# Query weights loaded in two halves around the third chunk of x, and the first queries in two halves around its keys and values

## The edit

The load of WQ becomes two loads of 512 columns each, with a semaphore each; chunk 2 of x is loaded between them. TensorE does query blocks 0 to 3 of chunk 0, then the first scores and the keys and values of chunk 2, then query blocks 4 to 7, and only then the small products of the global rows. ScalarE and VectorE follow the same order.

```diff
 def work_turns():
-    for p in range(8):
+    for p in range(4):
         turn(("q", 0, p))
     keys_values(2)
+    for p in range(4, 8):
+        turn(("q", 0, p))
     keys_values(3)
...
 def sync_program(e):
-        e.wait_ge(s_wq, 16)
+        e.wait_ge(s_wq[0], 16)
         rope_chunk(2)
...
 def gpsimd_program(e):
+        def query_weights(half):
+            cols = slice(512 * half, 512 * (half + 1))
+            e.dma_start(WQ[:].rearrange("p (c n) -> p c n", n=1024)[:, :, cols],
+                        wq_d[:, cols].rearrange("(c p) n -> p c n", p=128)).then_inc(s_wq[half], 16)
...
-        rows_first(WQ[:], wq_d[:, :], 1024).then_inc(s_wq, 16)
+        query_weights(0)
         x_chunk(2)
+        query_weights(1)
         x_chunk(3)
...
 def tensor_program(e):
-        e.wait_ge(s_wq, 16)
+        e.wait_ge(s_wq[0], 16)
+        for p in range(4):
+            queries(0, p)
+        scores(0, 0)
+        scores(0, 1)
+        e.wait_ge(s_x[2], 16)
+        keys(2)
+        scores(0, 2)
+        scores(0, 3)
+        values(2)
+        scores(0, 4)
+        e.wait_ge(s_wq[1], 16)
+        for p in range(4, 8):
+            queries(0, p)
+        e.wait_ge(s_wq[1], 16)
         e.wait_ge(s_gs, 4)
         # small products of the global rows with WK, WQ and WV
...
-        for p in range(8):
-            queries(0, p)
-        scores(0, 0)
-        scores(0, 1)
-        e.wait_ge(s_x[2], 16)
-        keys(2)
-        scores(0, 2)
-        scores(0, 3)
-        values(2)
-        scores(0, 4)
         e.wait_ge(s_x[3], 16)
         keys(3)
         values(3)
...
 def scalar_program(e):
-        for p in range(8):
+        for p in range(4):
             raw_rows(4 + p, ("q", 0, p), BQS[:, p:p + 1], 0.125)
         score_exp(0, 0)
         score_exp(0, 1)
         raw_keys(2)
         for u in range(2, 5):
             score_exp(0, u)
+        for p in range(4, 8):
+            raw_rows(6 + p, ("q", 0, p), BQS[:, p:p + 1], 0.125)
         raw_keys(3)
...
 def vector_program(e):
+        for p in range(4):
+            first_query_rope(p)
+        keys_values(2)
+        for p in range(4, 8):
+            first_query_rope(p)
         # small steps on the global rows
...
-        for p in range(8):
-            first_query_rope(p)
         # VGZ, from the values of the global rows
-        keys_values(2)
         keys_values(3)
```

More of the change, by code:

```diff
@@ L321, in build_program @@
     s_gi = sem("position_index_landed")
-    s_wk, s_wv, s_wq, s_wo = sem("wk_landed"), sem("wv_landed"), sem("wq_landed"), sem("wo_landed")
+    s_wk, s_wv, s_wo = sem("wk_landed"), sem("wv_landed"), sem("wo_landed")
+    s_wq = [sem(f"wq_half_landed{i}") for i in range(2)]
     s_bvb = sem("bv_rows_landed")
@@ L928, in raw_keys @@
             for kc in range(2):
-                n = 2 * c + kc if c < 2 else 8 + 2 * c + kc
+                n = 2 * c + kc + (0, 0, 4, 8)[c]
                 raw_rows(n, ("k", kc, c), CF[:, C_BK + kc:C_BK + kc + 1], 1.0)
```

## The program it belongs to

```python
# one transformer layer; x is (8, 2048, 1024); 16 heads, 4 key/value groups of width 64
q, k, v = x @ Wq + bq, x @ Wk + bk, x @ Wv + bv        # q and k are rotated (rope)
mask = |i - j| <= 256  or  i global  or  j global       # 4 global positions
out = softmax(q k^T / 8 + mask) v                       # k, v shared by 4 heads
x = layernorm(x + out @ Wo + bo)
logits = x @ gate_w.T                                   # 8 experts, best 2 per token
x = layernorm(x + sum over the 2 chosen experts of w_e * (x @ expert_w[e].T))
```

## The kernel as it stood

| what | value |
|---|---|
| median of 3 runs | 656.11 us |
| the profiled execution's own time | 657.5 us |
| span of the profile's core (slowest of 8; 646.5 to 655.7) | 655.7 us |
| TensorE matmul busy | 480.7 us (73%) |
| VectorE, ScalarE, GpSimd busy | 362.7, 326.1, 275.9 us |
| chain that ended last | PE 41%, DVE 24%, ACT 12%, DMA 12%, of it the load of WQ 6% |
| the software queue (weights and x) | 44.87 MB, 42.1% of 16 engines |

### Its profile

The page is one execution under the profiler, slowest core; times in us unless marked ns, Lnnn a source line. Parts: engine busy times, 40 slices in busy tenths (PEclk is TensorE's granted clock), DMA queues, the critical chain, the costliest instruction groups (busy, mean ns, idle before and its releaser), DMA issues.

```text
span 655.7 us, 9080 instructions; the slowest of 8 cores (646.5 to 655.7 us)
## 1 busy us (share of the span) xinstructions
PE 480.7 (73%) x3164; PEld 227.4 (35%) x3164; DVE 362.7 (55%) x781; ACT 326.1 (50%) x467; POOL 275.9 (42%) x272
## 2 busy tenths in 40 slices
PE   0559988888999899998886472379999999960000
PEld 0235443333434343443332132245555555530000
DVE  5736865565998879995565146611111111107785
ACT  0002438875888677888996032012222222224687
POOL 7000206565776766766776011222222222108780
PEclk9987989998999899999999795579999999995555
DMA  8999524897585948382921994454444444416996
GB/s 116 155 177 166 112 66 50 99 109 84 93 101 125 102 110 172 51 105 89 175 83 48 264 294 145 142 197 140 137 142 129 128 142 138 109 64 184 276 323 241
DMA packets 37522, 91.61 MB, mean 140 GB/s; under 512 B 3408, under 2 KB 10964, under 8 KB 37096
## 3 DMA queue, kind: packets, MB, share of 16 engines
q0 software_dynamic: 16800, 44.87, 42.1%
q1 hardware_dynamic: 14440, 33.58, 14.7%
q10 hardware_dynamic: 6240, 12.58, 6.3%
HBM read 94.45 MB, written 35.39 MB: 198 GB/s over the span
## 4 chain that ended last, share of the span: by engine, by line
PE 41%; DVE 24%; ACT 12%; DMA 12%; POOL 5%; issue 4%; ACTq 2%; POOLq 0%; DVEq 0%
PE mp L858 21%; DMA WQ<-wq 6%; ACT ES L884 5%; DVE AT L1211 4%; PE wb L588 4%; PE pv L621 4%; DVE QP L1078 3%; PE mp_t L841 3%; ACT LR L895 3%; DMA YC<-ys,RI 2%; DVE RS L1081 2%; ACTq L870 2%; DVE QP L1083 2%; POOL YA L552 2%; PE wb L651 2%
## 5 line engine op out<-in xcount | busy, mean ns | idle before, releaser
L516 POOL TENSOR_TENSOR ES<-ES,CB 128x256 bf16<-128x256 bf16 (+1 forms) x160 | 145.0, 921 | 154.2 <-ACT ES L884 94.2
L884 ACT ACTIVATE ES<-sp 128x1024 bf16<-128x1024 f32 (+2 forms) x160 | 143.5, 956 | 35.9 <-PE sp L607 35.8
L858 PE MATMUL mp<-EW,XGT 128*128 x624 | 142.1, 381 | 0.0
L989 ACT CAST YB<-mp 128x1024 bf16<-128x1024 f32 x39 | 39.5, 1012 | 140.8 <-PE mp L858 140.8
L1411 DVE COPY XGT<-mp_t 128x1024 bf16<-128x1024 bf16 x39 | 26.9, 691 | 130.3 <-PE mp_t L841 130.0
L621 PE MATMUL pv<-ES,VB 128*128 128x512 bf16 (+2 forms) x448 | 86.1, 310 | 14.3 <-DVE AT L1211 14.3
L536 POOL DMA_INDIRECT XG<-x1s,RI x39 | 37.0, 949 | 130.8 <-PE mp_t L841 103.7
L858 PEld LDWEIGHTS mp<-EW,XGT 128*128 128x128 bf16 x624 | 59.8, 98 | 65.8 <-issue 1.8
L588 PE MATMUL wb<-XB,WQ 128*128 128x512 bf16 x256 | 62.5, 394 | 6.6 <-DVE XT L1254 4.7
L1211 DVE TENSOR_TENSOR AT<-pv,LR 64x512 bf16<-64x512 f32 x64 | 43.9, 686 | 34.9 <-ACT LR L898 33.9
L607 PE MATMUL sp<-QP,KB 64*128 64x512 bf16 (+2 forms) x448 | 54.3, 310 | 1.3 <-ACT ES L884 1.3
(11 more groups left out here) (180 smaller groups left out, 626.7 us busy)
## 6 DMA issues: line engine op xcount, KB each, us to landing
ewb<-ewt POOLq DMA_DIRECT2D x6, 2048.0 KB, 22.3
EW<-ewb ACTq DMA_DIRECT2D x6, 2048.0 KB, 19.4
ys<-YB SPq DMA_DIRECT2D x39, 256.0 KB, 2.1
XR<-xstd SPq DMA_DIRECT2D x16, 512.0 KB, 7.8
out<-SC SPq DMA_DIRECT2D x16, 512.0 KB, 5.6
XB<-xfm POOLq DMA_DIRECT2D x4, 1024.0 KB, 38.2
x1s<-AT SPq DMA_DIRECT2D x16, 256.0 KB, 2.9
EW<-ewt POOLq DMA_DIRECT2D x2, 2048.0 KB, 20.4
```

Of the source, the lines that this page charges most:

```text
L516: e.tensor_tensor(v, v, m, ALU.mult).then_inc(s_mask, 1)
L858: i = e.matmul(mp[a % 2][:, 512 * half:512 * (half + 1)], XGT[a % 2][:, 128 * ci:128 * (ci + 1)], EW[:, DynSlice(v + (1024 * ci + 512 * ha ...
L884: e.activation(dst, src, AF.Exp).then_inc(s_sr[n % 2], 1)
L989: e.copy(YB[a % 2][:], mp[a % 2][:]).then_inc(s_yr, 1)
```

## Measured

Change in run time: -1.1%.

| | before | changed |
|---|---|---|
| median | 657.72 us (4 runs) | 649.09 us (4 runs, 647.27 to 649.67) |
| ratio | | 0.9886, 95% interval 0.9857 to 0.9915 |
| span of the slowest core in the profile (range of the 8) | 655.7 us (646.5 to 655.7) | 647.8 us (632.2 to 647.8) |

A ratio of 0.9886 is 7.5 us of 657.72; the interval makes it 5.6 to 9.4 us. The gain is clear of the measurement, and under 2%. The ratios leave disturbed executions out, so they can differ from those of the medians.

A forecast was written before the change was run, and what follows sets the result against it. Transfers were taken to set the pace where the change acts, ScalarE and its chain in the loop behind. Waits of 4.1 + 1.3 and clock of 1.5 to 2 made about 7 us: 656.1 - 7 = 649.2 us, range 645.5 to 655.0.

The forecast's parts named there:

- The wait for the weights goes: TensorE before the first query block: its idle 4.13 us, until the query weights land at 48.62, disappears; counted as 4.1 us.
- The wait for VectorE goes: TensorE ahead of the last chunk's keys: the wait of 1.30 us for VectorE disappears; counted as 1.3 us.
- The clock gives 1.5 to 2 us: TensorE from 48.6 to 68.3 us: without the idle stretch, the granted clock of 0.83 rises, gaining 1.5 to 2 us.
- Landings: Load queue, 8 to 8.6 us per piece: first half 43.5 to 44, third chunk 52, second half 60 to 61, fourth 68 to 69.5.
- Last keys at 71 or 72: TensorE begins the last chunk's keys at 71 or 72 us, against 78.33, after the small products of the global rows.
- Short rows as the way to a slower kernel: Load queue: halves' shorter rows take 12 us per piece, fourth chunk lands at 83, 661 us; slower by over 2%: 0.03.
- The gain is kept to the end: Loop behind the setup: bound by ScalarE and its chain, loads issued at its own steps, so about 7 us stays.

## Afterwards

### Why the prediction was right

The prediction was 649.2 us (645.5 to 655.0), within 2%; measured 649.09, and 7.5 us (5.6 to 9.4) less than before by the ratio, where about 7 were forecast. The mechanism was right. That the two times agree to 0.1 us is luck: the interval of the gain is 3.8 us wide, the forecast subtracted from 656.1, a median that a fourth execution moved to 657.7, and inside the sum two terms were off, one by 1.3 us too much and one by 0.5 to 1 us too little.

**The main cause.** TensorE no longer waits for 2 MB of query weights before the first queries. With the first half of the weights loaded first and chunk 2 of x right behind it, it finds work landed whenever it gets there, and its clock doesn't fall. From the end of the small transposes to the last chunk's keys TensorE takes 27.0 us in place of 34.5 (means of the eight cores), 7.5 less. Of the four combinations that were run, only the one with all three pieces (halves, chunk 2 between them, new order of work) does it:

| loads | order of work | ratio to before |
|---|---|---|
| half, chunk 2, half, chunk 3 | new | 0.9886 |
| all weights, chunk 2, chunk 3 | new | 1.0005 |
| half, half, chunk 2, chunk 3 | new | 1.0023 |
| half, chunk 2, half, chunk 3 | old | 1.0117 |

With the weights whole, the wait for them came back (3.54 us on the slowest core). With the halves back to back, the queries still began at 44.7 us, but TensorE then waited 5.36 us for chunk 2 (slowest core). With the loads changed alone, everything waited for the second half, 15.66 us on the slowest core, and the time rose by 7.7 us.

**The sum, term by term.** From the end of the small transposes behind chunk 1's values to the start of the last chunk's keys, TensorE took 33.84 us before (44.49 to 78.33, core 2) and 26.97 after (45.91 to 72.88, core 3), 6.87 less. These are the slowest cores of the two profiles. After the change all cores lie within 0.3 us of this; before it they spread from 33.8 to 35.3, with 3.9 to 5.6 us of waiting for the weights, so core 2 understates the mean gain of 7.5.

| term | before | after | gain | forecast |
|---|---|---|---|---|
| waits | 4.13 + 1.30 | 0.60 + 0.71 | 4.12 | 5.4 |
| small products of the global rows | 4.39 | 3.28 | 1.11 | with the queries |
| eight query blocks | 15.33 | 13.91 | 1.42 | both 1.5 to 2 |
| scores, keys and values of chunk 2 | 8.69 | 8.47 | 0.22 | 0 |

- *The wait for the weights goes (4.1 us):* right.
- *The wait for VectorE goes (1.3 us):* wrong. The wait of 1.30 us ahead of the last keys is gone, but VectorE also empties the PSUM banks of the values, and the new order has a wait for it ahead of each group of four queries, 0.60 and 0.71 us. The two are as long together as the old one, so this term gave nothing.
- *The clock gives 1.5 to 2 us:* right in kind, too small: 2.5 us in the table (1.11 and 1.42). This made up for a part of the term before it. The granted clock from 48.6 to 68.3 us was 0.83 before and 1.00 after, on the cores compared here. In the kernel before, the first seven of the 63 steps from one query matmul of 512 columns to the next took 0.40 to 0.43 us (the lower level, 1.2 GHz), the others 0.22 (the upper). When the wait of the kernel before was filled with 18 matmuls, the four cores whose clock stayed at 1.00 came to the last keys 2 us sooner after the landing than the kernel before. The Trainium skill, "TensorE: Matmul & The Clock Gate", section "HAM oscillation — how this bites in real kernels", tells of such waits for DMA that bring the array's clock down; the trace agrees, with the numbers above.
- *Landings:* 8 to 8.6 us were forecast for each piece. The first half came 8.0 us after chunk 1 and chunk 2 7.3 us later. The second half and the last chunk took 15.1 us together, so the last chunk was there at 64.9 and not at 68 to 69.5. This had no effect: TensorE asked for it at about 71. The forecast had read the third chunk of the kernel before as landed at 57.2; that is when the next load had been issued behind it, and the chunk was there at 56.65.
- *Last keys at 71 or 72:* 70.93 in the mean, 78.33 before.
- *Short rows as the way to a slower kernel:* the forecast's strongest way to be wrong was that halves, with rows half as long, load at 12 us per piece. It didn't come. From the landing of chunk 1 to that of chunk 2, the halves back to back took 22.4 us and the whole load 21.7 with the same order of work (21.6 and 22.0 in two more profiles with the whole load), so the cut cost 0.4 to 0.8 us. The Trainium skill, "DMA: Bandwidth & Descriptors", section "Why small descriptors are slow (HBM only)", names a fixed cost of some 3 cycles and 32 bytes of metadata per descriptor, 27% on one of 256 bytes. An estimate by that page for the rows of 2 KB here is 3 cycles on 64, under 5%. The trace agrees in size: 0.4 to 0.8 us is 3 to 6% of the 14.2 us of the whole load.
- *The gain is kept to the end:* right. The loop starts 7.2 us earlier and its projection tail 7.8. The forecast called the loop bound by ScalarE, busy for 47.08 of 56 us; TensorE was busy for 47.22 of the same 56, so that number doesn't single out ScalarE. That the gain is kept doesn't hang on it.

**What the forecast left out.** VectorE has the last four rotations and the small steps on the global rows right ahead of the last chunk's keys. VectorE's timeline on core 3, changed kernel:

```profile
71.93 0.42 DVE L1099 TENSOR_TENSOR QP<-QP,RS 128x512 bf16<-128x512 bf16 x1
72.27 0.16 DVE L1163 TENSOR_TENSOR MS<-pv,CF 128x8 f32<-128x8 f32 x1
...
74.32 1.19 DVE L1180 TENSOR_TENSOR MS<-MS,CSG 128x40 f32<-128x40 f32 x1
...
76.96 1.41 DVE L1201 TENSOR_TENSOR VGZ<-pv,CF 64x256 bf16<-64x256 f32 x4
78.30 0.01 DVE L1093 LOAD_MASK_SELECT RS<-RS  x1
```

ScalarE had the last keys ready at 75.5 us; VectorE came to them at 78.30, and TensorE waited 2.15 us between two pairs of value tiles. From the start of the last keys to the products with the global queries it was 9.76 us on this core; in the mean of the cores 8.75 (7.7 to 9.8), against 8.37 before. So the cost was 0.4 us in the mean, too small to matter here. With the weights loaded whole and the new order of work, the same stretch took 9.36 us, and on seven of eight cores TensorE waited for VectorE between the value tiles (0.16 to 1.98 us). What that order had won at the last keys, 0.9 us, was gone at the products with the global queries (38.1 us after the landing, before 38.0) and was 0.5 us at the start of the loop, below what the time can show.

**What stays open.** The profile has the first expert matmul 9.9 us earlier while the loop's end is 7.8 earlier. No run ties those 2 us to the change. Between these two points the kernels are the same, and the stretch takes 67.4 to 69.2 us in the mean of the cores in the profiles of the kernel before and of the four other runs, and 67.0 in the changed kernel, so most of it is within what profiles differ by; the interval of the ratio holds both sums. The new order was also always changed on TensorE, ScalarE and VectorE together, so what each engine's part is worth wasn't tried.

### What to carry to other kernels

A load that many consumers wait for is worth cutting only if the order of the queue and the order of the consumers are changed with it: put behind each piece what will be wanted next, and let no early consumer need the last piece. Here, with one of the three missing, the gain was gone or the kernel 7.7 us slower. Price a wait of TensorE with the slow matmuls behind it: here 4.1 us of waiting cost 2 to 2.5 us more in clock. And a wait that a new order takes away can come back elsewhere: 1.3 us that the forecast counted as gained came back as two waits of 0.60 and 0.71 us.

### What was not expected of the hardware

- A small vector step took six times as long beside GpSimd. The product of the shuffled global rows with their sines (128x40 elements) took 0.20 us on all eight cores before, at 51.89 us on core 2, and 1.19 us on core 3 of the changed kernel, at 74.32, where GpSimd's first five mask products were running (from 72.41 us on, for 3.67 us). It isn't the new place as such: on the other seven cores of the same execution GpSimd's first product came 1.7 to 4.6 us after the start of the step, and the step took 0.20 us there too. The rotations show the same in the kernel before: between 30 and 110 us, the 348 products of 128x512 on all cores that had no GpSimd product beside them took 0.43 us at most, and the 48 that had one took 0.70 us in the median and up to 1.37. In the changed kernel 61 had one, and most of these were no longer than the rest (median 0.43, up to 1.37). No run took GpSimd's work away by itself.
- Filling a wait with matmuls kept the clock on four cores of eight only: 18 matmuls lasted 4.06 us at the upper level, and where 0.56 to 3.40 us of waiting was left behind them the granted clock of the stretch behind fell to 0.83 to 0.91 all the same. Where at most 0.18 us was left it stayed at 1.00.
- The time at which chunk 1 lands differs by 5.3 us between cores of one execution in the changed kernel (32.5 to 37.8 us), and by 7.7 with the halves back to back (31.2 to 38.9), and a core's whole schedule shifts with it. Milestones had to be compared as means of eight cores, or from a landing on.
